# Masks of one head in four as a bound on its exponentials: VectorE in place of TensorE

**Trace summary.** The page is one execution under the profiler, slowest core; times in us unless marked ns, Lnnn a source line. Parts: engine busy times, 40 slices in busy tenths (PEclk is TensorE's granted clock), DMA queues, the critical chain, the costliest instruction groups (busy, mean ns, idle before and its releaser), DMA issues.

```text
span 5581.4 us, 101033 instructions
## 1 busy us (share of the span) xinstructions
PE 4947.9 (89%) x40898; PEld 2781.1 (50%) x41312; DVE 3499.3 (63%) x6335; ACT 2779.2 (50%) x5505; POOL 641.2 (11%) x660
## 2 busy tenths in 40 slices
PE   5888888888888888888899999999999999999999
PEld 2454445555544455554455445554455445554456
DVE  4666666656666655666556666666666666666664
ACT  1465555556555555654454444444444444444444
POOL 1111111111111111111110101010110101001000
PEclk7799999999999999998899999999999999999999
DMA  2112112221211222222222222222222222222211
GB/s 58 33 44 51 39 45 53 53 56 44 53 37 45 52 54 54 47 57 58 62 68 69 68 65 70 68 75 63 70 74 64 75 61 74 72 69 69 62 48 63
DMA packets 167977, 326.98 MB, mean 59 GB/s; under 512 B 25656, under 2 KB 76624, under 8 KB 167520
## 3 DMA queue, kind: packets, MB, share of 16 engines
q1 hardware_dynamic: 167520, 320.49, 23.2%
HBM read 237.40 MB, written 4.19 MB: 43 GB/s over the span
## 4 chain that ended last, share of the span: by engine, by line
PE 42%; DVE 4%; ACT 3%; issue 1%; POOL 1%; DVEq 0%
PE a L657 7%; PE sums L695 7%; PE a L665 6%; PE d L771 6%; PE a L759 5%; PE d L679 3%; DVE d L810 2%; ACT probs_c L966 1%; PE d L733 1%; PE d L580 1%; PE a L607 1%; PE d L727 1%; PE a L640 1%; PE d L600 1%; PE d L613 1%
## 5 line engine op out<-in xcount | busy, mean ns | idle before, releaser
L966 ACT ACTIVATE probs_c<-a 128x512 f32<-128x512 f32 (+1 forms) x3584 | 1833.9, 563 | 2227.4 <-PE a L665 2224.9
L803 DVE TENSOR_REDUCE chunk_max<-d 128x2 f32<-128x808 f32 x1024 | 1005.4, 998 | 563.1 <-PE d L679 558.1
L810 DVE CUSTOM_DVE_ANT_0 d<-d,mcross_q 128x808 f32<-128x808 f32 x1024 | 1023.3, 1012 | 500.9 <-PE d L679 498.0
L695 PE MATMUL sums<-probs_c,vc 128*32 128x256 f32 x13312 | 1113.0, 407 | 13.1 <-PEq L1233 12.9
L665 PE MATMUL a<-qc,kc 25*128 25x256 f32 (+1 forms) x6656 | 926.7, 339 | 185.4 <-ACT probs_c L966 148.7
L679 PE MATMUL d<-kc,qc 24*128 24x404 f32 x4096 | 1066.6, 429 | 26.6 <-DVE vc L871 9.1
L665 PEld LDWEIGHTS a<-qc,kc 25*128 25x128 f32 (+1 forms) x6656 | 544.7, 186 | 876.0 <-issue 411.5
L771 PE MATMUL d<-w_back,hidden 128*128 128x128 f32 x4352 | 604.4, 297 | 35.4 <-DVE chunk_max L810 26.7
L771 PEld LDWEIGHTS d<-w_back,hidden 128*128 128x128 f32 x4352 | 556.1, 207 | 93.5 <-DVE chunk_max L810 36.3
L759 PE MATMUL a<-xT_e,w_in 128*128 128x256 f32 x2176 | 534.2, 390 | 19.8 <-ACT hidden L985 19.8
L657 PE MATMUL a<-mcross_k,ident_b 128*128 128x512 bf16 (+1 forms) x1507 | 484.0, 376 | 61.2 <-ACT probs_c L966 27.4
(11 more groups left out here) (157 smaller groups left out, 4468.0 us busy)
## 6 DMA issues: line engine op xcount, KB each, us to landing
w_in<-in_experts SPq DMA_DIRECT2D x272, 256.0 KB, 2.8
w_back<-in_experts SPq DMA_DIRECT2D x272, 256.0 KB, 3.0
kc<-k_hi SPq DMA_DIRECT2D x1024, 50.0 KB
ctxT<-in_ctxT SPq DMA_DIRECT2D x32, 800.5 KB, 5.8
kc<-k_lo SPq DMA_DIRECT2D x512, 50.0 KB
mask_words<-in_mcross SPq DMA_DIRECT2D x32, 800.5 KB
mask_words<-in_mcrossT SPq DMA_DIRECT2D x32, 768.0 KB
out_x<-xe SPq DMA_DIRECT2D x32, 128.0 KB, 1.8
```

The lines of the kernel that those rows point to most:

```text
L695: last = pe.matmul(acc[HP * j:HP * j + HP, :], T["vc"][x.p][0:x.kn, v0:v0 + HP], probs_of(T, x)[0:x.kn, j, half:half + S], start=x.j == 0, ...
L803: done = dve.tensor_reduce(T["chunk_max"][:, x.g % 2, x.i, x.j:x.j + 2, x.c], tile[:].rearrange("p (h n) -> p h n", h=2)[:, :, 0:CHUNK], A ...
L810: done = dve.tensor_tensor_reduce(both, both, mask, 1.0, -3e38, ALU.add, ALU.max, T["chunk_max"][:, x.g % 2, x.i, x.j, x.c:x.c + 1])
L966: act.activation(probs_of(T, x)[0:x.kn, x.j, 0:n], tile[0:x.kn, 0:n], ACT.Exp, scale=SCALE).then_inc(M["a_read"], 1)
```

**Old kernel.**

- time, median of 3 runs: 5589.59 us (5583.91 to 5694.77)
- profiled execution, its own time: 5582.74 us
- its span: 5581.4 us
- PE busy: 4947.9 us (89%)
- DVE busy: 3499.3 us (63%)
- ACT busy: 2779.2 us (50%)
- mask matmuls L657: 1507 recorded, 484.0 us busy, 376 ns mean
- maxima with mask, L810 (layer 1): 1024, 1023.3 us busy, 1012 ns mean
- exponentials L966: 3584, 1833.9 us busy, 563 ns mean

**Task.**

```python
# layer 1, cross-attention: xq is (16, 256, 128), xk = xv is (16, 1601, 128)
scores = jnp.einsum('bhqd,bhkd->bhqk', q, k) / jnp.sqrt(jnp.float32(DK))
scores = jnp.where(mask[:, None, :, :] == 0, NEG, scores)      # NEG = -65504.0
attn = jax.nn.softmax(scores, axis=-1)
out = jnp.einsum('bhqk,bhkd->bhqd', attn, v)
...
mask_BxSxS2_if1 = jnp.where(jnp.ones((16, 256, 1601), dtype=bool), 1, 0).astype(jnp.int32)
```

**Change tried.** In layer 1 head 0 of each group no longer gets its mask by PE (`BY_VECTOR = 1`). Its unmasked scores are exponentiated, and VectorE then takes min(mask + 2, exponential) in place: the mask of keys is now 0 or -2, and so a masked exponential becomes at most 0, an unmasked one at most 2. The sums of that key step wait for this (`limited`). PE's mask matmuls of the other three heads multiply the 0 or -2 with 2^100 times the identity. A new step MF, once for each batch, has PE sum each query's masks over all 1601 keys with a matrix of ones; VectorE compares the sum with -2 x 1601 and adds the result, 1 for a query without any key, to the batch's mask tiles.

```diff
--- before.py
+++ after.py
@@ -63,6 +63,9 @@
 LAST = 2 * B
 
 
+BY_VECTOR = 1
+
+
 def spans(n, step):
     return [(a, min(step, n - a)) for a in range(0, n, step)]
 
@@ -107,10 +110,10 @@
 
 COST = {"SC": 0.2, "WV": 0.42, "MC": 0.1, "MS": 0.8, "SS": 0.35, "WS": 0.85, "QP": 1.75, "KC": 1.6, "VC": 1.4,
         "EF": 0.87, "ES": 1.8, "OT": 0.9, "OPT": 0.45, "OPM": 0.3, "XT": 0.45, "EBT": 0.3, "EBM": 0.3, "RT": 0.2,
-        "NC": 0.45, "NS": 0.45, "SV": 0.5}
+        "NC": 0.45, "NS": 0.45, "SV": 0.5, "MF": 1.4}
 LATER = {"XT": 1.5, "RM1": 1.5, "LN1": 1.5, "RM2": 3.5, "LN2": 4.0, "OT": 2.0, "OPT": 1.5, "OPM": 1.0, "RT": 3.0,
          "R2": 3.0, "R3": 3.0, "EBT": 1.5, "EBM": 1.0, "NS": 1.5, "ML": 8.0}
-D_RING = ("QP", "SV", "MS", "NS", "MC", "NC", "OT", "OPM", "KC", "VC", "RT", "EBM", "ES")
+D_RING = ("QP", "SV", "MS", "NS", "MC", "NC", "OT", "OPM", "KC", "VC", "RT", "EBM", "ES", "MF")
 A_RING = ("XT", "SS", "WS", "SC", "OPT", "EBT", "EF")
 
 
@@ -199,8 +202,9 @@
         out = []
         for i in range(2, 7):
             out += self.mask(p, i, batch)
-            self.at["mcross", p] = out[-1]
-        return out
+            if i < 4:
+                self.at["mcross", p] = out[-1]
+        return out + [self.put(("limits", p), "MF", "mask", p=p)]
 
     def mask(self, p, i, batch):
         load = self.put("words", "ML", p=p, i=i, batch=batch)
@@ -309,8 +313,13 @@
             sc = self.put("sc", "SC", l=l, p=p, g=g, i=kp, j=j, kn=kn, last=kp == KP - 1)
             if kp == j == 0:
                 sc.of["nc"] = self.at.get(("nc", g))
-                sc.of["mask"] = self.at.get(("mcross", p))
+            if kp == g == 0 and l:
+                sc.of["mask"] = self.at.get(("limits", p))
             steps.append(sc)
+            if j == 0:
+                self.at["first"] = sc
+            if pair:
+                sc.of["first"] = self.at["first"]
         if pair:
             for kt in key_tiles(sc):
                 step = self.make("WV", l=l, p=p, g=g, i=kp, j=kt, kn=kn, last=kt == KT - 1)
@@ -438,7 +447,7 @@
 
     of_kind, rings = {}, {"d": [], "a": []}
     slots = {"d": 2, "a": 3}
-    moved, loaded, groups, tanhs = {}, {}, 0, 0
+    moved, loaded, groups, tanhs, limits = {}, {}, 0, 0, 0
     place = {id(x): i for i, x in enumerate(order)}
     for x in order:
         x.n = of_kind.get(x.kind, 0)
@@ -455,6 +464,9 @@
             x.slot = x.i % EXPERT_SLOTS
             x.c = loaded.get((x.j, x.slot), 0)
             loaded[x.j, x.slot] = x.c + 1
+        elif x.kind == "SC" and x.l == 1:
+            limits += x.j == 0
+            x.c = limits
         elif x.kind == "WV":
             x.c = groups
             groups += x.last
@@ -498,7 +510,7 @@
 NAMES = ("d_made", "d_read", "a_made", "a_read", "sums_made", "sums_read", "qx_split", "q_made", "maxima_made",
          "ln_step", "ln_var", "ln_root", "ln_scaled", "scaled", "rm_var", "rm_root", "rm_done", "rt_step", "rt_read", "rt_first",
          "rt_exp", "rt_second", "rt_gate", "rt_done", "bias_added", "silu_done", "key_high", "rows_inverted",
-         "masks_made", "x_loaded", "ctx_loaded", "words_loaded")
+         "masks_made", "full_found", "limited", "x_loaded", "ctx_loaded", "words_loaded")
 MOVES = HG * 3
 
 
@@ -555,6 +567,11 @@
         if x.prior.kind == "EF" and x.prior.l == 1:
             pe.wait_ge(M["silu_done"], x.prior.j + 1)
     return x.slot
+
+
+def masked(x):
+
+    return x.l == 1 and x.j >= BY_VECTOR
 
 
 def tensor_program(pe, T, M, order):
@@ -650,11 +667,11 @@
                 if "nc" in y.of:
                     pe.wait_ge(M["d_read"], in_ring(y.of["nc"]))
                 if "mask" in y.of:
-                    pe.wait_ge(M["masks_made"], nth(y.of["mask"]))
-                if y.l:
+                    pe.wait_ge(M["d_read"], in_ring(y.of["mask"]))
+                if masked(y):
                     n = len(key_tiles(y))
                     mask = T["mcross_k"][y.p][0:y.kn, 2 * y.i:2 * y.i + n, :].rearrange("p a b -> p (a b)")
-                    pe.matmul(T["a"][y.slot][0:y.kn, 0:n * S], T["ident_b"][0:y.kn, 0:y.kn], mask, start=True,
+                    pe.matmul(T["a"][y.slot][0:y.kn, 0:n * S], T["ident_big"][0:y.kn, 0:y.kn], mask, start=True,
                               stop=False)
             for half in range(2):
                 for y in scores:
@@ -664,7 +681,7 @@
                     rows, ends = head_rows(y.j, ROWS + 1), kt == key_tiles(y)[-1]
                     last = pe.matmul(T["a"][y.slot][0:y.kn, half * S:(half + 1) * S],
                                      T["kc"][rows, y.g, kt * P:kt * P + y.kn], T["qc"][y.p][rows, y.g, :],
-                                     start=not y.l, stop=not y.l or ends)
+                                     start=not masked(y), stop=not masked(y) or ends)
                     if ends:
                         last.then_inc(M["a_made"], 1)
                 for y in maxima[half:half + 1]:
@@ -688,6 +705,8 @@
                     pe.wait_ge(M["sums_read"], x.c - 1)
             if "sc" in x.of:
                 pe.wait_ge(M["a_read"], in_ring(x.of["sc"]))
+                if x.l:
+                    pe.wait_ge(M["limited"], x.of["sc"].c)
             acc = T["sums"][:, x.g % 2 * S:(x.g % 2 + 1) * S]
             half = x.j % 2 * S
             for j in range(HG):
@@ -732,6 +751,12 @@
                 at = n // 3 * BANK + n % 3 * VCOLS
                 last = pe.matmul(tile[0:kn, at:at + VCOLS], T["ctxT"][:, k0:k0 + kn], T["w_val"][:, x.l, 1, :],
                                  start=True, stop=True)
+            last.then_inc(M["d_made"], 1)
+        elif x.kind == "MF":
+            pe.wait_ge(M["masks_made"], nth(x.of["mask"]))
+            for kt, (_, kn) in enumerate(spans(SK, P)):
+                last = pe.matmul(tile[:, 0:S], T["ones_b"][0:kn, :], T["mcross_k"][x.p][0:kn, kt, :], start=kt == 0,
+                                 stop=kt == KT - 1)
             last.then_inc(M["d_made"], 1)
         elif x.kind == "RT":
             pe.wait_ge(M["a_read"], in_ring(x.of["xeT"]))
@@ -798,6 +823,15 @@
         elif x.kind in ("NS", "NC"):
             q = T["qs"] if x.kind == "NS" else T["qc"][x.p]
             dve.tensor_tensor(q[:, x.g, :], tile[:, 0:S], q[:, x.g, :].bitcast(F32), ALU.add).then_inc(M["d_read"], 1)
+        elif x.kind == "SC" and x.l and x.j == 3 and BY_VECTOR:
+            dve.wait_ge(M["a_read"], in_ring(x.of["first"]))
+            if "mask" in x.of:
+                dve.wait_ge(M["d_read"], in_ring(x.of["mask"]))
+            n = len(key_tiles(x))
+            probs = probs_of(T, x)[0:x.kn, 0:BY_VECTOR, 0:n * S]
+            mask = T["mcross_k"][x.p][0:x.kn, 2 * x.i:2 * x.i + n, :].rearrange("p a b -> p (a b)")
+            dve.scalar_tensor_tensor(out=probs, in0=wide(mask, BY_VECTOR), scalar=2.0, in1=probs, op0=ALU.add,
+                                     op1=ALU.min).then_inc(M["limited"], 1)
         elif x.kind == "MC":
             if x.l == 0:
                 done = dve.tensor_reduce(T["chunk_max"][:, x.g % 2, x.i, x.j:x.j + 2, x.c],
@@ -877,7 +911,15 @@
             if "ss" in x.of:
                 dve.wait_ge(M["a_made"], in_ring(x.of["ss"]))
             dve.wait_ge(M["words_loaded"], 16 * nth(x.of["words"]))
-            dve.tensor_scalar(dest, view, 0, -BIG, ALU.is_equal, ALU.mult).then_inc(M["masks_made"], 1)
+            dve.tensor_scalar(dest, view, 0, -2.0 if x.i >= 4 else -BIG, ALU.is_equal,
+                              ALU.mult).then_inc(M["masks_made"], 1)
+        elif x.kind == "MF":
+            dve.tensor_scalar(T["no_key"][:], tile[:, 0:S], -2.0 * SK, None, ALU.is_equal).then_inc(M["full_found"], 1)
+            dve.wait_ge(M["full_found"], nth(x))
+            for rows, tiles in ((slice(0, P), slice(0, MASK_FULL)), (slice(0, SK - MASK_FULL * P), slice(MASK_FULL, KT))):
+                some = T["mcross_k"][x.p][rows, tiles, :]
+                done = dve.tensor_tensor(some, some, wide(T["no_key"][rows, :], tiles.stop - tiles.start), ALU.add)
+            done.then_inc(M["d_read"], 1)
         elif x.kind in ("RT", "R2", "R3"):
             lg, gate, top, idx, idxf = T["lg"], T["gate"], T["top"], T["idx"], T["idxf"]
             if x.kind == "RT":
@@ -1138,7 +1180,8 @@
         return [sb(f"{name}{n}", shape, dtype) for n in range(2)]
 
     T = {
-        "ident": sb("ident", [P, P]), "ident_b": sb("ident_b", [P, P], BF16), "iota": sb("iota", [P, E0]),
+        "ident": sb("ident", [P, P]), "ident_b": sb("ident_b", [P, P], BF16),
+        "ident_big": sb("ident_big", [P, P], BF16), "ones_b": sb("ones_b", [P, P], BF16), "no_key": sb("no_key", [P, S], BF16), "iota": sb("iota", [P, E0]),
         "causal_q": sb("causal_q", [P, QT, S], BF16), "causal_k": sb("causal_k", [P, QT, S], BF16),
         "w_pad": sb("w_pad", [P, 2, 3, NG, P]), "b_pad": sb("b_pad", [P, 2, 3, NG]),
         "low_rows": sb("low_rows", [P, 2]), "w_key": sb("w_key", [P, 2, D]), "w_val": sb("w_val", [P, 2, 2, VCOLS]),
@@ -1200,6 +1243,8 @@
```

(2 more changed lines are left out.)

**Forecast.** PE was taken to bound layer 1: 91 us of mask matmuls removed and 23 us added gave about -68 us, plus 20 us of waits, so 5590 - 68 + 20, about 5542 us; range 5508 to 5598 us.

**Outcome.** The kernel now needs 2.8% more time.

The change made the kernel slower. The median of 10 runs is 5847.46 us (5719.21 to 5873.65), that of 10 runs of the kernel before 5691.23 us. Layer 0, whose program is the same in all kernels, takes some 2715 us in some executions and 2820 to 2860 us in others (the kernel before ran in 5567 to 5632 us or in 5668 to 5731 us), so the ratio, 1.0282 with a 95% interval of 1.0238 to 1.0326, compares only the executions of the faster kind of both kernels. The forecast was 5542 us, range 5508 to 5598.

What follows compares the result with a forecast made beforehand.

Steps and rivals of the forecast that it cites:

- a removed mask matmul: PE in layer 1: one full mask matmul is worth 0.22 us, a short one about 0.11.
- the 91 us of work that was reckoned as removed: PE in layer 1, per mask matmuls removed: 384 full at 0.22 us plus 64 short at 0.11, sum 91 us.
- The prediction's way to a slower end: VectorE, nearly 80% busy, holds back the two-deep maxima ring: 0.15 us in each of 896 beats, 134 us, about 5656 us.
- the 20 us allowed: PE's waits for VectorE in layer 1 should grow as maxima are evicted later at times; 20 us allowed.
- The first step: Layer 1: PE bounds it, busy 752.5 of 800 us, so work it is spared counts almost in full.
- The granted clock of 0.98: PE's clock in layer 1 between 3600 and 4400 us, read from the profile before the change.
- 23 were reckoned: PE work added for counting keys: 13 matmuls of 256 columns for each of 16 batches, 208 x 0.11 = 23 us.
- The bound's duration: VectorE in layer 1: 384 bounds over 128x512 f32, at most 0.69 us each, 0.26 ms in all.
- Its share: VectorE's busy share in layer 1, forecast to go from 68% to about 78%.

**Why the prediction was wrong.**

**The main cause: PE's granted clock.** In the kernel before layer 1 ran almost wholly at 2.4 GHz: of 2815 us only 147 us at 1.2 GHz. After the change it was 553 us of 2993.5. A microsecond at the lower clock costs 0.39 us by executions of one and the same kernel, and 0.45 us by a pair of mask matmuls (0.53 us at the upper clock, 0.97 us at the lower), so the 406 us more are worth some 158 to 183 us (an estimate), and layer 1 became 178.5 us longer. Either half of the change lowers the clock alone: with only the mask matmuls of head 0 left out layer 1 took 2884 us with 382 us at the low clock, with only the bound on VectorE added it took 2942 us with 379 us at the low clock. With only the count of keys added it took 2827 us with 127 us at the low clock, and the kernel was no slower than can be measured (1.0034, 0.999 to 1.0079).

**Not the difference in layer 0.** Layer 0, the same program in all kernels, took 117 and 144 us longer in the profiled executions of the first two of these kernels, also at a lower clock, so one must ask whether layer 1 had its low clock from the execution and not from the edit. The changed kernel answers for itself: its trace has 553 us at the low clock in layer 1 with a layer 0 as short as before (2711.6 against 2716.6 us). For the two parts the whole executions answer. From time and granted clock, the kernel before spent 657 to 1077 us at 1.2 GHz in its 22 executions, those with a long layer 0 included; with only the masks of head 0 left out the five executions spent 1135 to 1482 us there, with only the bound added 1136 to 1288 us.

**How leaving out matmuls lengthens the layer.** The prediction took a removed mask matmul for 0.22 us of PE's time won. In each beat, the work on a pair of heads, PE waits for two score tiles to be emptied; the first head's mask was work that it did between the two waits. The same place of the order in a round of layer 1, as timelines (start us, us, engine, line). Before:

```profile
3087.61 0.39 PE L657 MATMUL a<-mcross_k,ident_b 128*128 128x512 bf16 x1
...
3088.40 0.39 PE L657 MATMUL a<-mcross_k,ident_b 128*128 128x512 bf16 x1 [0.40 <-ACT probs_c L966]
...
3090.09 0.60 PE L657 MATMUL a<-mcross_k,ident_b 128*128 128x512 bf16 x2
...
3092.55 1.09 PE L709 MATMUL d<-ident,o_c 128*128 128x128 f32 x8 [0.44 <-DVE chunk_max L810]
```

With only the mask matmuls of head 0 left out:

```profile
3207.93 0.38 PE L657 MATMUL a<-mcross_k,ident_b 128*128 128x512 bf16 x1 [0.81 <-ACT probs_c L966]
...
3210.30 1.03 PE L657 MATMUL a<-mcross_k,ident_b 128*128 128x512 bf16 x2
...
3211.27 0.28 PEld L665 LDWEIGHTS a<-qc,kc 25*128 25x128 f32 x2 [0.84 <-issue]
...
3213.68 1.97 PE L709 MATMUL d<-ident,o_c 128*128 128x128 f32 x8 [0.94 <-DVE chunk_max L810]
```

Before, PE multiplied one mask, waited 0.40 us for ScalarE, and multiplied the other. Without the first it waits 0.81 us in one piece for the same exponential, and so wins nothing here. Just after this its clock falls, and each matmul that follows takes nearly twice as long: two masks 1.03 us instead of 0.60, the eight transposes at L709 1.97 instead of 1.09. The windows around the fall (length, PE, PEld, DVE, ACT, POOL busy; the third number from the end is the granted clock):

```profile
3201.90:3208.70 6.80, 5.99 (x58) 2.63 (x58) 4.70 (x14) 3.87 (x10) 0.03 (x1) 1.00 0.28 36
3208.70:3218.90 10.20, 9.26 (x35) 4.26 (x31) 4.83 (x10) 2.17 (x4) 2.12 (x4) 0.50 0.75 208
```

Over layer 1 the loads of L657 waited for ScalarE (line waited for: us, times, longest) as follows before:

```profile
PEld a L657 <- ACT probs_c L966: 114.5, 272, 0.8
```

and with only those matmuls left out:

```profile
PEld a L657 <- ACT probs_c L966: 200.5, 358, 1.3
```

86 us more of waiting for the weight loads, against the 91 us of work that was reckoned as removed. Not all of it is idle time of PE, since a load can wait while matmuls still run, and part of it fell at the lower clock. The changed kernel shows the same, 202.2 us.

**How the bound does it.** The prediction's way to a slower end had PE wait for VectorE's maxima in many beats. With the bound these waits do grow, but in few places. PE's waits for VectorE before:

```profile
PE d L600 <- DVE chunk_max L810: 19.4, 31, 1.8
...
PE d L709 <- DVE chunk_max L810: 7.8, 16, 0.9
...
PE d L720 <- DVE chunk_max L810: 3.0, 14, 0.2
```

With only the bound added (L607, L718, L729 are the same steps):

```profile
PE d L607 <- DVE chunk_max L826: 28.6, 38, 2.4
...
PE d L718 <- DVE chunk_max L826: 16.2, 16, 1.1
...
PE d L729 <- DVE chunk_max L826: 11.4, 14, 0.8
```

That is 26 us more in three lines, near the 20 us allowed. The direct waits were near their size; what goes with them, the lower clock, was left out. In the changed kernel the worst place of a round looks like this, as windows:

```profile
3500.00:3507.00 7.00, 4.40 (x38) 2.07 (x37) 5.41 (x6) 1.40 (x3) 5.33 (x3) 0.99 0.00 1
3507.00:3541.00 34.00, 32.12 (x155) 13.66 (x157) 19.69 (x35) 8.86 (x19) 2.52 (x4) 0.50 0.21 44
```

In 7 us PE worked 4.40 us and waited for VectorE twice, 1.24 and 0.82 us. Then the clock was low for 34 us, although PE was busy in 32.12 of them. Over all falls of the clock in layer 1, PE was busy for 82% of the last microseconds before the fall in the kernel before, 85% with the masks left out, 83% with the bound alone, 78% in the changed kernel, against 92 to 96% in stretches of the same length at full clock. The falls come after spells of waiting. That these spells are what makes them is likely but not shown: no run varied the waits alone with all work held equal.

The Trainium skill, in TensorE: Matmul & The Clock Gate, section A second HAM failure mode: psum-queue depth-cycling, tells of a kernel whose TensorE idles briefly between groups of matmuls, often enough that its clock goes back and forth between the two levels. The trace agrees for the changed kernel: the spells at the lower clock in layer 1 went from 24 before to 59 after, and the two falls shown above follow waits of at most 1.24 us for PSUM tiles. With only the bound added it was another picture, 22 spells, fewer than before but longer, 17 us on average.

**Point by point.** The first step, that PE bounds layer 1 and that work taken from it counts almost in full, failed twice: most of the removed 91 us came back as waits for ScalarE, and the clock fell. The granted clock of 0.98 was read as a property of the stretch and carried over unchanged; the same stretch ran at 0.93 after the change. To see what was left without the clock, take its cost out of layer 1, 0.45 us for each low-clock microsecond (an estimate). Leaving out the masks is then worth -37 us (2815 - 66 = 2749 before, 2884 - 172 = 2712), not -91; the bound costs 22 us, where 20 were allowed; the count costs 21 us, where 23 were reckoned. At 0.39 the three are -23, +36 and +19 us. So even at an unchanged clock the change would have gained next to nothing, and the changed kernel's own figure says so: 2993.5 - 249 = 2745 us against 2749, and at 0.39 it is 20 us longer than before. The bound's duration was put too low: the full-size ones took 711 ns on average against at most 690, and the 64 short ones, 26 us in all, were not in the sum, so VectorE took on 0.30 ms and not 0.26. Its share was put too high all the same (2124.6 of 2993.5 us, 71%; 78% was forecast for a shorter layer). The way to the slower end named in the prediction, 0.15 us more wait for maxima in each beat, came to 5656 us, 66 more than before, where the measured ratio of 1.0282 is some 158 us. It had the direction, but the wrong mechanism: PE's waits for maxima grew by 26 us with the bound alone, not by 134, and the rest is a slower clock in spells.

**What stays open.** Why taking the count away from the changed kernel gave the longest time at the low clock (703 us, layer 1 of 3014 us), and why masks put back beside the bound did not help (550 us), is not explained. It is the time at the low clock that does not add up: it grew by 235 us without the masks, by 232 with the bound and fell by 20 with the count, yet it grew by 403 us with bound and count together. What is left of layer 1 without the clock's cost (at 0.39) is nearer to a sum: bound and count together cost 58 us, against 36 and 19 alone; without the masks and with the bound, but without the count, it is 31 us less than the two alone give. One execution of the kernel with only the masks left out does not fit the price: 5701.65 us, the shortest of its five, had the lowest granted clock, 0.870, where the others had 0.895 to 0.901; it left no trace.

**What to carry to other kernels.**

When PE is busy for 94% of a stretch at nearly full clock, read what ends each of its short waits before taking work away: matmuls that lie between two waits for the same engine are not worth their full time, since the waits close up behind them (here 23 to 37 us of a reckoned 91). And treat the granted clock as something a change can lose: in this kernel 69 us were lost by doing less on PE, and 127 us by loading an engine that PE seldom waited for. After such a change look first at the clock line and only then at the busy times. To price the clock, compare executions of one kernel that differ in it: their work is the same.

**What the runs showed of the hardware.**

A microsecond at 1.2 GHz instead of 2.4 cost 0.39 us here, where a stretch that went by TensorE's clock at every moment would lose 0.5. It is the slope over the 22 executions of the kernel before (5566 to 5730 us in span, 657 to 1077 us at the lower clock) and over the 13 of the changed kernel.

The low clock can outlast the wait by far: 34 us low after 7 us in which PE was busy for 4.40, while in other places it came back after 10.2 us. The falls recur at the same places of a round: the spells of 34 us began at 3507, 4070, 4633 and 5197 us, each three rounds after the last.

VectorE's conversion of a query mask (L914, 128x1601 words) runs 32 times in the changed kernel, and its durations fall in two groups. The 16 that ran with no GpSimd instruction beside them took 0.98 us. The 16 others all began while GpSimd's tensor_tensor on SBUF was running, took 1.87 to 3.08 us, and ended some 0.85 us after it. In the kernel before it is the same, with 1.88 to 2.69 us. One of the long ones (start us, us):

```profile
3504.49 2.36 POOL L1051 TENSOR_TENSOR ks<-q_sum,q_high 128x1024 fp32r<-128x1024 f32 x1
3504.62 3.07 DVE L914 TENSOR_SCALAR mcross_q<-mask_words 128x1601 bf16<-128x1601 int32 x1
...
3508.08 2.39 PE L746 MATMUL d<-ctxT,w_key 128*128 128x512 f32 x4 [1.46 <-DVE xe L866]
```

PE waits 1.46 us for what was queued behind it, from just before the 34 us at the low clock to 1 us into them. The bounds show the same: of the 384 over 128x512 the 354 that began with no GpSimd instruction running took at most 0.69 us, the 30 others up to 2.66 us. The Trainium skill, in SBUF — State Buffer, section SBUF: two separate sides, says that GpSimd shares a pair of ports with a VectorE instruction that runs in a two-port mode or reads two inputs from SBUF (then only if the GpSimd instruction reads SBUF too), and that whichever starts first holds the pair to its end while the other stands still. The trace agrees: the bound reads two inputs from SBUF, and the conversions that began behind GpSimd's instruction ended after it every time; in which mode the conversion runs no row shows.
